# A transformer kernel whose first attention norms and turns only batch 0 before its first head pair, and the other batches inside the pair loop

## The diff under test

`layernorm` and `transpose_x` no longer stand ahead of the attention's block; their work is in it. X of batch 0, the identity and pair 0's weights are loaded first. VectorE measures and norms batch 0, TensorE turns it, and the six projections of pair 0 go to six different banks. VectorE measures the other batches between these steps and takes four of the six subtractions of pair 0; GpSimd keeps two. Batches 1 to 3 are normed by GpSimd in pairs 1 to 3, and turned and copied in pairs 2 to 4, in the banks that the route of a batch uses in later pairs.

```diff
-def transpose_x(nc, X, XT, rstd, shift, ident, ident_loaded, banks):
...
-        FIRST = [f for f in FILLS if f[0] != "y"]
+        FIRST = [("q", 0, "act"), ("k", 0, "dve"), ("q", 1, "act"), ("k", 1, "act"), ("v", 0, "act"), ("v", 1, "act")]
...
+        FIRST_BANKS = [G[:, :], O[:, :], S[0][:, 0:GC], S[0][:, GC:], S[1][:, 0:GC], S[1][:, GC:]]
...
-        layernorm(nc, X, mean_var, rstd, shift, "a", await_x, load_all)
-        transpose_x(nc, X, XT, rstd, shift, ident, ident_loaded,
-                    [S[h][:, k * GC:(k + 1) * GC] for h in range(2) for k in range(2)])
...
+            def load_x(b):
+                ts = slice(b * BT, (b + 1) * BT)
+                sp.dma_start(X[:, ts, :], x.rearrange("(t p) c -> p t c", p=P)[:, ts, :]).then_inc(x_loaded[b], 16)
+
+            load_x(0)
+            sp.dma_start(ident[:, :], ident_in).then_inc(ident_loaded, 16)
+            sp.dma_start(wqk[:, 0, :, :], wqk_in[0]).then_inc(pair_loaded[0], 16)
+            for b in range(1, B):
+                load_x(b)
+            sp.dma_start(causal_f[:, :], causal_in).then_inc(cst_loaded, 16)
+            sp.dma_start(wv[:, :, :], wv_in.rearrange("n p c -> p n c")).then_inc(cst_loaded, 16)
+            sp.dma_start(wqk[:, 1, :, :], wqk_in[1]).then_inc(pair_loaded[1], 16)
+            sp.dma_start(wu[:, 1, :], wu_in[0]).then_inc(wu_loaded[1], 16)
...
+            def turn_input(b, banks):
+                for h in range(2):
+                    pe.wait_ge(xn_normed, BT * b + GT * (h + 1))
+                    for k in range(GT):
+                        last = nc.tensor.transpose(banks[h][:, k * P:(k + 1) * P], xn_a[:, h * GT + k, :], ident[:, :])
+                    last.then_inc(xn_turned, 1)
+
+            pe.wait_ge(ident_loaded, 16)
+            turn_input(0, [TP[0][:, :], TP[1][:, :]])
             pe.wait_ge(pair_loaded[0], 16)
-            pe.wait_ge(cst_loaded, 32)
             for n, (kind, half, _) in enumerate(FIRST):
-                pe.wait_ge(g_act, sum(f[2] == "act" for f in FIRST[:n]))
-                pe.wait_ge(g_dve, sum(f[2] == "dve" for f in FIRST[:n]))
-                pair_fill(kind, half, 0, 0, 0)
+                pe.wait_ge(xt_copied, 1 if n < 2 else 2)
+                if kind == "v":
+                    pe.wait_ge(cst_loaded, 32)
+                pair_fill(kind, half, 0, 0, 0, FIRST_BANKS[n])
             pe.wait_ge(cst_cast, 2)
+            pe.wait_ge(g_act, fills_done(-1, 0, "act"))
+            pe.wait_ge(g_dve, fills_done(-1, 0, "dve"))
...
+                    if j + u or h:
+                        pe.wait_ge(q_split, (2 * j + u) * 2 + h + 1)
+                        pe.wait_ge(k_split, (2 * j + u) * 4 + 2 * h + 2)
+                    else:
+                        pe.wait_ge(first_split, 4)
...
+                if 2 <= pair <= B:
+                    turn_input(pair - 1, FREE)
...
+                if 2 <= pair <= B:
+                    pe.wait_ge(xt_copied, 2 * pair)
...
+            def copy_input(b, banks):
+                for h in range(2):
+                    act.wait_ge(xn_turned, 2 * b + h + 1)
+                    at = b * N + h * GC
+                    nc.scalar.activation(XT[:, at:at + GC], banks[h], ACT.Copy).then_inc(xt_copied, 1)
+
+            def root(n, ts):
+                act.wait_ge(ln_var, n)
+                nc.scalar.activation(rstd[:, ts], rstd[:, ts], ACT.Sqrt).then_inc(ln_std, 1)
+
+            def empty_first(n):
+                act.wait_ge(proj_ready, n + 1)
+                empty_act(FIRST[n][0], FIRST[n][1], 0, FIRST_BANKS[n])
 
             def part(n, par, a_done, d_done):
                 act.wait_ge(g_act, a_done)
@@ -895,8 +882,17 @@
                 round_part(lambda dst, src: nc.scalar.activation(dst, src, ACT.Copy), n, par, 0)\
                     .then_inc(part_act, 1)
 
-            for n in range(3):
-                part(n, 0, first_copied("q" if n == 0 else "k", "act"), first_copied("k", "dve"))
+            root(1, slice(0, BT))
+            copy_input(0, [TP[0][:, :], TP[1][:, :]])
+            empty_first(0)
+            empty_first(2)
+            root(2, slice(BT, NT))
+            part(0, 0, first_copied("q", "act"), 0)
+            empty_first(3)
+            for n in (1, 2):
+                part(n, 0, first_copied("k", "act"), first_copied("k", "dve"))
+            empty_first(4)
+            empty_first(5)
...
+                if 2 <= pair <= B and i == 1:
+                    copy_input(pair - 1, FREE)
...
+            def measure(b):
+                dve.wait_ge(x_loaded[b], 16)
+                for k in range(BT):
+                    ln.mark(nc.vector.bn_stats(stats_a[:, k, :], X[:, b * BT + k, :]))
+                ln.wait()
+                for k in range(BT):
+                    ln.mark(nc.vector.bn_aggr(mean_var[:, b * BT + k, :], stats_a[:, k, :]))
+                ln.wait()
+
+            def variance(ts):
+                nc.vector.tensor_scalar(rstd[:, ts], mean_var[:, ts, 1], EPS_LN, None, ALU.add).then_inc(ln_var, 1)
+
+            def invert_root(n, ts):
+                dve.wait_ge(ln_std, n)
+                ln.mark(nc.vector.reciprocal(rstd[:, ts], rstd[:, ts]))
+                ln.wait()
+                nc.vector.scalar_tensor_tensor(out=shift[:, ts], in0=mean_var[:, ts, 0], scalar=-1.0, in1=rstd[:, ts],
+                                               op0=ALU.mult, op1=ALU.mult).then_inc(ln_ready, 1)
+                dve.wait_ge(ln_ready, n)
...
+            def first_q(h):
+                dve.wait_ge(part_act if h == 0 else part_dve, 1)
+                nc.vector.tensor_tensor(Q2[OTHER[h], 0, h, :], QT[OWN[h], :], Q2[OWN[h], 0, h, :].bitcast(F32),
+                                        ALU.subtract).then_inc(first_split, 1)
+
+            def first_k(n):
+                dve.wait_ge(part_act, 2)
+                nc.vector.tensor_tensor(KL[(OWN, OTHER)[n][0], 0, 0, :], KT[OWN[0], :], KH[OWN[0], 0, 0, :].bitcast(F32),
+                                        ALU.subtract).then_inc(first_split, 1)
+
+            measure(0)
+            variance(slice(0, BT))
+            invert_root(1, slice(0, BT))
+            for k in range(BT):
+                nc.vector.tensor_scalar(xn_a[:, k, :], X[:, k, :], rstd[:, k:k + 1], shift[:, k:k + 1],
+                                        ALU.mult, ALU.add).then_inc(xn_normed, 1)
+            measure(1)
+            dve.wait_ge(cst_loaded, 32)
+            nc.vector.tensor_copy(causal[:, :], causal_f[:, :]).then_inc(cst_cast, 1)
+            nc.vector.tensor_copy(ident_bf[:, :], ident[:, :]).then_inc(cst_cast, 1)
+            measure(2)
+            dve.wait_ge(proj_ready, 2)
+            nc.vector.tensor_copy(KT[:, 0:GC], FIRST_BANKS[1]).then_inc(g_dve, 1)
+            measure(3)
+            variance(slice(BT, NT))
+            part(0, 0, first_copied("q", "act"), 0)
+            first_q(1)
+            invert_root(2, slice(BT, NT))
+            first_q(0)
+            for n in (1, 2):
+                part(n, 0, first_copied("k", "act"), first_copied("k", "dve"))
+            for n in range(2):
+                first_k(n)
...
+                if 1 <= pair < B:
+                    pool.wait_ge(ln_ready, 2)
+                    pool.wait_ge(xn_turned, 2 * pair)
+                    for k in range(BT):
+                        t = pair * BT + k
+                        nc.gpsimd.tensor_scalar(xn_a[:, k, :], X[:, t, :], rstd[:, t:t + 1], shift[:, t:t + 1],
+                                                ALU.mult, ALU.add).then_inc(xn_normed, 1)
+                    pool.wait_ge(xn_normed, BT * (pair + 1))
...
-            split(0, 0)
+            route.pool_clear(pool)
+            nc.gpsimd.iota(slot_pos[:, :, :, :], [[P, GS], [-CAP, 2], [-2 * CAP, GE // 2]], 0, 1).then_inc(pos_ready, 1)
+            pool.wait_ge(pos_ready, 1)
+            pool.wait_ge(route.lists_cleared, 2)
+            pool.wait_ge(part_dve, 2)
+            for n in range(2):
+                pool.nop(nofuse=True)
+                nc.gpsimd.tensor_tensor(KL[(OWN, OTHER)[n][1], 0, 1, :], KT[OWN[1], :], KH[OWN[1], 0, 1, :].bitcast(F32),
+                                        ALU.subtract).then_inc(k_split, 1)
+                pool.wait_ge(k_split, n + 1)
+            pool.wait_ge(first_split, 4)
+            pool.sem_inc(k_split, 2)
+            pool.sem_inc(q_split, 2)
```

More of the change, by code:

```diff
@@ L493, in attention_a @@
         shared_out = PT[:, 0, :, 0:GC]
+        stats_a = sb("stats_a", [P, BT, 6])
+        xn_a = sb("xn_a", [P, BT, C])
         negmax = sb("negmax", [P, 2, 2])
@@ L510, in attention_a @@
         route_loaded = sem("route_loaded")
+        ln_step = sem("ln_step")
+        ln_var = sem("ln_var")
+        ln_std = sem("ln_std")
+        ln_ready = sem("ln_ready")
+        xn_normed = sem("xn_normed_a")
+        xn_turned = sem("xn_turned_a")
+        xt_copied = sem("xt_copied_a")
+        first_split = sem("first_split")
         w_loaded = sem("w_loaded")
@@ L625, in _ @@
         def _(sp):
```

(33 more changed lines are left out.)

## What the kernel has to compute

```python
def _L0_attn_a_ref(x, w_q, w_k, w_v, w_u, b_u):
    h, hd = (HEADS, HIDDEN)                      # 16, 64
    q = (x @ w_q).reshape(bs, n, h, hd)
    k = (x @ w_k).reshape(bs, n, h, hd)
    v = (x @ w_v).reshape(bs, n, h, hd)
    ...
    dot = jnp.einsum('bqhd,bkhd->bhqk', q, k)
    dot = jnp.where(causal, dot, jnp.asarray(-jnp.inf, dtype=dot.dtype))
    att = jax.nn.softmax(dot, axis=-1)
    out = jnp.einsum('bhqk,bkhd->bqhd', att, v).reshape(bs, n, h * hd)
    return out @ w_u + b_u
...
x = x + _L0_attn_a_ref(_layernorm(x, axis=-1), ...)
x = x + _L0_ffn_ref(_layernorm(x, axis=-1), ...)
x = x + _L0_attn_b_ref(_layernorm(x, axis=-1), ...)
x = x + _L0_ffn_ref(_layernorm(x, axis=-1), ...)
```

## Baseline

| what | us |
|---|---|
| median of 3 runs (lowest, highest) | 1758.87 (1756.45, 1762.97) |
| the profiled execution: its time, its span | 1761.38, 1759.2 |
| VectorE measures 32 tiles | 4.90 to 13.84 |
| VectorE norms 32 tiles, TensorE turns them, ScalarE copies | 15.26 to 24.90 |
| six projections of pair 0 and their copies | 25.91 to 41.98 |
| GpSimd's six subtractions for pair 0 | 43.07 to 57.88 |
| first score matmuls: head 0, head 1 | 53.15, 58.14 |
| busy over the span: TensorE, VectorE, ScalarE, GpSimd | 1597.9, 1178.0, 901.2, 635.3 |

### One profiled run, no edit

How to read it: one execution, slowest core, us unless ns; L and a number is a source line. 1 busy time by engine, 2 the same in 40 slices (tenths; PEclk the granted TensorE clock), 3 DMA queues, 4 the chain that set the end, 5 groups by cost and what they waited for, 6 DMA issues and landing times. The chain is left out here.

```text
span 1759.2 us, 33752 instructions
## 1 busy us (share of the span) xinstructions
PE 1597.9 (91%) x12444; PEld 1235.9 (70%) x12444; DVE 1178.0 (67%) x2419; ACT 901.2 (51%) x1943; POOL 635.3 (36%) x381
## 2 busy tenths in 40 slices
PE   4799999999999999999999999999978997658799
PEld 2577777777777777777777777777656775446677
DVE  4466776667667766766776776677554685568567
ACT  2566666666666666666666666666431202123110
POOL 0633444334444333544433454433046002042700
PEclk8799999999999999999999999999997998958899
DMA  3000000000000000000000000000402000030201
GB/s 88 5 6 6 6 6 10 6 6 6 18 6 6 17 6 6 6 18 6 10 12 6 6 6 18 10 6 12 115 24 54 1 1 10 1 98 6 54 6 44
DMA packets 49533, 32.22 MB, mean 18 GB/s; under 512 B 11616, under 2 KB 48224, under 8 KB 49120
## 3 DMA queue, kind: packets, MB, share of 16 engines
q1 hardware_dynamic: 47072, 25.37, 5.4%
q0 software_dynamic: 2304, 4.72, 1.1%
HBM read 21.69 MB, written 8.39 MB: 17 GB/s over the span
## 5 line engine op out<-in xcount | busy, mean ns | idle before, releaser
L945 ACT ACTIVATE probs<-S,negmax 128x640 f32<-128x640 f32 (+7 forms) x512 | 379.6, 741 | 362.7 <-DVE negmax L1120 358.9
L1120 DVE TENSOR_REDUCE negmax<-S 128x1 f32<-128x640 f32 (+7 forms) x512 | 385.8, 754 | 250.3 <-PE S L707 229.8
L704 PE MATMUL S<-wide 128*128 128x512 f32 (+3 forms) x1536 | 401.2, 370 | 19.1 <-POOL wide L1188 14.2
L724 PE MATMUL TP<-ident,probs 128*128 128x128 f32 x2304 | 352.9, 280 | 16.1 <-ACT PT L912 12.6
L724 PEld LDWEIGHTS TP<-ident,probs 128*128 128x128 f32 x2304 | 253.5, 141 | 157.9 <-issue 94.3
L1188 POOL TENSOR_TENSOR wide<-KT,wide 64x1024 fp32r<-64x1024 f32 x128 | 311.7, 2435 | 104.1 <-ACT wide L895 89.3
L737 PE MATMUL O<-PT,V 128*64 128x128 f32 x4608 | 307.9, 278 | 0.0
L704 PEld LDWEIGHTS S<-wide 128*128 128x128 f32 x1536 | 253.6, 192 | 49.7 <-issue 25.6
L1051 DVE COPY PT<-TP 128x512 f32<-128x512 f32 (+3 forms) x384 | 201.5, 552 | 126.9 <-PE TP L724 124.8
L1181 POOL TENSOR_TENSOR wide<-QT,wide 64x1024 fp32r<-64x1024 f32 x64 | 151.8, 2372 | 353.0 <-ACT wide L895 324.8
L737 PEld LDWEIGHTS O<-PT,V 128*64 128x64 f32 x4608 | 246.3, 137 | 20.2 <-issue 5.4
(11 more groups left out here) (239 smaller groups left out, 1948.1 us busy)
## 6 DMA issues: line engine op xcount, KB each, us to landing
wqk<-wqk_in SPq DMA_DIRECT2D x34, 128.0 KB, 2.1
table<-xn_f SPq DMA_DIRECT2D x8, 512.0 KB, 3.4
w<-w_in SPq DMA_DIRECT2D x8, 512.0 KB, 8.6
wu<-wu_in SPq DMA_DIRECT2D x33, 64.0 KB, 2.0
X<-x_in SPq DMA_DIRECT2D x4, 512.0 KB, 6.0
table<-weights_f SPq DMA_DIRECT2D x8, 256.0 KB, 2.7
out<-X SPq DMA_DIRECT2D x8, 256.0 KB, 2.3
keylow<-keyrow_in SPq DMA_DIRECT2D x2, 512.0 KB, 6.2
```

Of the source, the lines that this page charges most:

```text
L704: nc.tensor.matmul(S[h][:, a * P:b * P], Q2[:, u, h, i * P:(i + 1) * P], part[:, u, h, a * P:b * P], start=part is KH, stop=part is KL and ...
L724: last = nc.tensor.transpose(TP[n % 2][:, (k - a) * P:(k - a + 1) * P], probs[:, h, pi % 2, k * P:(k + 1) * P], ident[:, :])
L945: nc.scalar.activation(probs[:, h, i % 2, 0:w], S[h][:, 0:w], ACT.Exp, bias=negmax[:, i % 2, h:h + 1], accum_out=rowsum[:, u, i, h:h + 1]) ...
L1120: nc.vector.tensor_reduce(out=negmax[:, i % 2, h:h + 1], in_=S[h][:, 0:(i + 1) * P], op=ALU.max, axis=AX.X, negate=True).then_inc(max_read ...
```

## A guess before measuring

Preparation ahead of the first scores, then TensorE in the pair loop, were taken as limits: 28.5 us off the start, 4 us given back in the loop, sum -24.5 us, giving 1734 us, range 1727 to 1742.

## Measured

The edit saved 1.1% of the run time.

The changed kernel took 1739.51 us (median of 4 runs, 1737.34 to 1741.59) against 1759.46 us for the kernel before (4 runs, the three named above and one more): a ratio of 0.9886, 95% interval 0.9862 to 0.991, or 20 us less. A later series gave 1737.35 us and 0.9875 (0.9858 to 0.9891).

The account below looks back on a forecast made before the run.

Parts of the forecast that it names:

- the start lies on the path and the loop passes the gain on: Before TensorE's first scores: preparation shortened by about 28.5 us, all of it in front of a TensorE-bound loop.
- turning three batches inside the loop costs about 4 us: Pair loop: three batches' transposes cost TensorE 3 us together, plus about 1 us for waits at shared banks.
- GpSimd's norms: Pair loop: eight norms at 444 ns, 3.6 us a pair, fit into GpSimd's idle time.
- The strongest way to the other side: Pair loop: GpSimd's norms delay splits, TensorE stands some 10 us in three pairs, near 1763 us; chance of slower 0.02.
- The gain at the start: Ahead of the loop: second head's first scores move from 58.14 to 29.5 us, about 28.5 us off the path.
- VectorE's four subtractions at 1.1 us: Pair 0's start: four 64x1024 subtractions at 1.1 us each, estimated between a 0.69 us cast and GpSimd's 2.4.
- GpSimd's two at 2.4 us: Pair 0's start: GpSimd's two subtractions of 2.4 us each run from about 24 to 29 us.
- the way to 27 us: Start: VectorE's chain, the longest after the four projections, lets the first head start at 27 us.
- The operations that the forecast names for VectorE: Start: three more batches of statistics (2.3 us each), the K copy, three casts (0.69 each), four subtractions (1.1 each).
- The first four projections: Pair 0's start: four projections at the low clock's 2.08 us each end near 19.5 us.

Follow-up runs that it names:

- A later series: The changed kernel run once more, unchanged, against the kernel before: 1737.35 us, ratio 0.9875 (0.9858 to 0.9891).
- second pair of traces: Changed kernel and kernel before, each traced once more without an edit; the changed one's ratio was 0.9875, the stretches behind the loop 499.8 and 500.5 us.
- first pair of traces: First traces of the changed kernel and the kernel before, spans 1739.8 and 1759.2 us; loop ends 1237.67 and 1260.78 us.

## Afterwards

### Why the prediction was right, and which of its terms was too large

The forecast was 1734 us (1727 to 1742), 24.5 us less than before; the kernel took 1739.5 us, 20 us less. The main cause of the measured outcome is that the preparation ahead of TensorE's first scores became shorter, above all because these scores no longer wait for work that pair 0 does not need. The second head's first scores moved from 58.1 us to 32.1 us, ahead of a loop in which TensorE is busy 36.6 of 36.7 us per pair in the kernel before, so that an earlier start is an earlier end. Deferral of batches 1 to 3 with one bank and GpSimd's six subtractions left as they were took 1741.67 us (ratio 0.990). Six banks and the divided subtractions with all four batches still turned first took 1747.2 us (ratio 0.9925).

- **That the start lies on the path and the loop passes the gain on: right.** GpSimd makes one copy a pair (the widening of the reciprocals) that marks the way along the loop. The gain of 27.1 us at the mark in pair 1 stood at 23.1 us 31 pairs later, and all but 0.3 us of the difference has a place, in pairs 2 to 4.
- **That turning three batches inside the loop costs about 4 us: right.** Pairs 2, 3 and 4 grew by 1.5, 1.1 and 1.1 us, 3.7 together. Eight transposes occupy TensorE for 1.04 us a pair, and GpSimd's norms (3.5 us a pair) fit into its idle time, as forecast: it was busy 19.1 of 36.9 us in pair 1. The strongest way to the other side, splits that come late because of these norms, did not happen.
- **The gain at the start, put at 28.5 us: too large; this is the term that missed.** It was 26.0 us at the second head's first scores in one pair of traces and 24.6 in the other. The forecast added up VectorE's four subtractions at 1.1 us and GpSimd's two at 2.4 us as if the two engines ran side by side. Two of VectorE's took 1.22 us, near that, but the two that stood beside GpSimd's took 3.25 us each, so that VectorE was done only at 30.23 us. GpSimd's two took 5.95 us instead of the 4.82 that two had needed alone, but they began early and ended at 29.15 us, where the forecast had them. So the first head started at 30.5 us instead of 27, and the second, which follows in TensorE's order, at 32.1 instead of 29.5. With GpSimd's two subtractions moved to VectorE as well, the same two took 2.47 us together, the first head started at 26.4 us, and the kernel took 1734.12 us (ratio 0.985). That run is the proof: same operation, same operands, only the neighbour gone.
- **Smaller errors on the way to 27 us.** The operations that the forecast names for VectorE add up to about 24.8 us; the other 2.2 us stood for nothing named, and that 26.4 us came out without the hold-up is in part luck. Its 2.4 us for one of GpSimd's subtractions was right (2.34 us alone), though the timeline rows that it named hold none. The first four projections ended at 16.5 us, not at 19.5, as the last two took 1.88 us together instead of 2.08 each; nothing was gained by it, because VectorE was measuring the last batch until 18.2 us.
- **What the forecast had no term for.** Behind the loop 3.7 us were lost in the traces that were compared first, in code that the change does not touch. They go with a lower granted clock at two places. Some 120 us ahead of the end it read 0.73 against 0.92 in the kernel before, and it costs some 2.3 us; but in a second pair of traces it was the other way round there (0.91 against 0.72), and the changed kernel was 0.7 us quicker behind the loop (499.8 against 500.5 us). So this part belongs to the execution and not to the change. Some 15 us behind the loop the clock read 0.83 in both traces of the changed kernel and 1.00 in both of the kernel before, which goes with a loss of 1.45 us. Of four kernels that differ from the changed one in a part of the start, only the one with all six subtractions on VectorE, which ended its loop earliest, read 0.83 as well. The cause is open.

In the first pair of traces the forecast was thus 5.1 us too large: 1.4 us at the start, as the gain stood in pair 1 (27.1 against 28.5), and 3.7 us behind the loop. In the second pair the gain in pair 1 was only 24.5 us, 4.0 too little, and 0.7 us were won behind the loop. The range was wide enough for either.

The parts of the change don't add up. At the end of the loop the deferral alone was 19.3 us ahead of the kernel before, the banks and splits with the deferral undone 15.7 us, both together 23.1 us. With the deferral in place, six banks instead of one brought 1.2 us there: the projections that wait for each other delayed GpSimd's first subtraction only from 19.84 to 21.01 us, as VectorE was measuring the other batches meanwhile. Splits moved back to GpSimd cost 2.6 us, although four subtractions of 2.4 us had been taken off it: with them it began at 19.84 us, with two only at 23.20, behind VectorE's share of the work, and then the two engines held each other up. What is shortened beside a longer chain shows only as far as it sticks out.

The contention could have been read in the trace of the kernel before. At the start, with GpSimd idle, VectorE's cast of Q took 0.69 us. In the loop the same cast falls together with GpSimd's subtractions, as in the first pair, where it ended 0.55 us behind GpSimd's:

```profile
68.37 2.37 POOL L1181 TENSOR_TENSOR wide<-QT,wide 64x1024 fp32r<-64x1024 f32 x1 [10.49 <-ACT wide L895]
...
69.26 2.03 DVE L568 CAST wide<-QT 64x1024 fp32r<-64x1024 f32 x1
```

Lines by form of the kernel before, 100 to 1200 us (busy us, mean ns, idle before):

```profile
L569 DVE CAST wide<-KT 64x1024 fp32r<-64x1024 f32 x58 | 49.4, 851 | 1.9
...
L568 DVE CAST wide<-QT 64x1024 fp32r<-64x1024 f32 x29 | 41.7, 1439 | 0.9
```

A mean of 1439 ns for what took 690 ns elsewhere, with the same shape and type, says that something stands in its way.

### What to carry to other kernels

Ahead of a loop that one engine fills, look for the shortest chain to that engine's first instruction and defer whatever the first round doesn't need; its cost inside the loop is then what it adds to the bound engine, here 1.1 to 1.5 us a batch. Before splitting a chain between VectorE and GpSimd, compare one operation's time beside a busy and an idle GpSimd: here VectorE alone did six subtractions sooner than both engines did them together. Value the parts of a change against the chain that is left, not by their own durations.

### What the runs showed of the hardware

VectorE and GpSimd held each other up for whole instructions. Beside GpSimd's subtractions a VectorE cast of 128x24 took 2.20 us, against 0.18 us with GpSimd idle, and a 64x1024 subtraction 3.25 us against 1.22. It was not a slowdown in proportion: an instruction of 24 columns lost as much (2.0 us) as one of 1,024. In the changed kernel four instructions met from 23.20 to 30.23 us, two of each engine. They ended in turn, GpSimd's at 25.87, VectorE's at 26.95, GpSimd's at 29.15 and VectorE's at 30.23 us:

```profile
23.20 2.67 POOL L1267 TENSOR_TENSOR wide<-KT,wide 64x1024 fp32r<-64x1024 f32 x1 [21.59 <-DVE wide L540]
...
23.70 3.25 DVE L1048 TENSOR_TENSOR wide<-KT,wide 64x1024 fp32r<-64x1024 f32 x1
...
26.02 3.13 POOL L1267 TENSOR_TENSOR wide<-KT,wide 64x1024 fp32r<-64x1024 f32 x1
...
26.98 3.25 DVE L1048 TENSOR_TENSOR wide<-KT,wide 64x1024 fp32r<-64x1024 f32 x1
```

From one end to the next it took 1.08, 2.20 and 1.08 us, near one VectorE subtraction alone (1.22) and one of GpSimd's alone (2.34). The whole took 7.0 us, close to the sum of their times alone (2 x 2.34 + 2 x 1.22 = 7.12), as if they had run one after the other. The Trainium skill, page "SBUF — State Buffer", section "SBUF: two separate sides", says that the port pair shared by the two engines is an exclusive lock, held for the whole instruction, while the other engine fully blocks, and counts VectorE operations with two SBUF inputs among those that take it against a GpSimd operation that reads SBUF. The traces here agree for the subtractions, 3.25 us against 1.22, each ending in its turn.

The granted clock behind the loop differed between two executions of the same kernel: in the same ten us of the last experts it read 0.92 and 0.72 in the kernel before, 0.73 and 0.91 in the changed one, and with it the stretch behind the loop varied by some 2 us. Over eight traces of kernels with the same code there it took 497.8 to 502.1 us. A difference of that size between two single traces is no evidence on a change.
